# Attention with the score and value products ordered in groups of four steps instead of two

## The diff under test

The body of `attn_pe` goes over the 32 steps in groups of four instead of two. A group issues the late second half of `scores_k`, then four times both halves of `scores_q` and the halves of `scores_k` (sixteen score halves in all), and then `values` four times. Before, a group had eight score halves and `values` twice. Nothing else changes: the same products, the same banks, the same leads of 16 and 2 steps, the same semaphores and the same order on the other engines.

```diff
             def body(i, v0):
-                for x in range(0, 32, 2):
-                    more_k = v0 is None or v0 + x + BLEAD < NV
+                for x in range(0, 32, 4):
                     more_q = v0 is None or v0 + x + ALEAD < NV
                     scores_k(i, x + 1, 1)
-                    if more_q:
-                        scores_q(i, x + ALEAD, 0)
-                        scores_q(i, x + ALEAD, 1)
-                    if more_k:
-                        scores_k(i, x + BLEAD, 0)
-                        scores_k(i, x + BLEAD, 1)
-                    if more_q:
-                        scores_q(i, x + ALEAD + 1, 0)
-                        scores_q(i, x + ALEAD + 1, 1)
-                    if more_k:
-                        scores_k(i, x + BLEAD + 1, 0)
-                    values(i, x)
-                    values(i, x + 1)
+                    for y in range(4):
+                        if more_q:
+                            scores_q(i, x + ALEAD + y, 0)
+                            scores_q(i, x + ALEAD + y, 1)
+                        if v0 is None or v0 + x + BLEAD + y < NV:
+                            scores_k(i, x + BLEAD + y, 0)
+                            if y < 3:
+                                scores_k(i, x + BLEAD + y, 1)
+                    for y in range(4):
+                        values(i, x + y)
```

## The computation

```python
q = jnp.einsum('bsd,dhe->bshe', x, Wq) + bq
k = jnp.einsum('bsd,dhe->bshe', x, Wk) + bk
v = jnp.einsum('bsd,dhe->bshe', x, Wv) + bv
z = jnp.einsum('bqhd,bkhd->bhqk', q * scale, k)
a = jax.nn.softmax(z, axis=-1)
o = jnp.einsum('bhqk,bkhd->bqhd', a, v)
```

## Baseline

| what | before |
|---|---|
| median of three executions, us | 1365.4 |
| the profiled execution, us | 1364.35 |
| its span in the trace, us | 1362.5 |
| TensorE busy over the span | 85% |
| VectorE busy over the span | 53% |
| ScalarE busy over the span | 50% |
| granted TensorE clock in the middle of both attentions | 1.00 |
| TensorE busy from 250 to 300 us (in the first attention) | 49.74 of 50 us |
| VectorE busy in that stretch | 43.63 us |
| ScalarE busy in that stretch | 38.35 us |
| `reduce_max` (L687), 384 in all, mean | 1214 ns |
| exponential of one half (L626), 768 in all, mean | 602 ns |

### Its profile

The page is one execution under the profiler, slowest core; times in us unless marked ns, Lnnn a source line. Parts: engine busy times, 40 slices in busy tenths (PEclk is TensorE's granted clock), DMA queues, the critical chain, the costliest instruction groups (busy, mean ns, idle before and its releaser), DMA issues. The chain is left out here.

```text
span 1362.5 us, 23025 instructions
## 1 busy us (share of the span) xinstructions
PE 1156.6 (85%) x7632; PEld 671.9 (49%) x7632; DVE 715.8 (53%) x1251; ACT 686.8 (50%) x1335; POOL 268.8 (20%) x460
## 2 busy tenths in 40 slices
PE   3789999999983999757448999999998985699992
PEld 2453333333382888621225333333336665488882
DVE  2688888888443000046467888888851135100003
ACT  2457777777830333236035777777784221333330
POOL 4223110011002344210012311111101000444431
PEclk9989999999975999978669999999999995799997
DMA  7032222222013466410213222222201011466665
GB/s 104 2 46 36 37 36 32 32 32 35 2 47 96 150 189 196 124 31 9 61 46 47 28 34 36 35 35 35 35 2 36 1 47 47 140 195 192 194 186 167
DMA packets 63253, 96.63 MB, mean 71 GB/s; under 512 B 21132, under 2 KB 41236, under 8 KB 62932
## 3 DMA queue, kind: packets, MB, share of 16 engines
q1 hardware_dynamic: 55972, 81.32, 26.4%
q0 software_dynamic: 7040, 13.90, 3.7%
q10 hardware_dynamic: 176, 0.59, 0.1%
HBM read 63.36 MB, written 13.24 MB: 56 GB/s over the span
## 5 line engine op out<-in xcount | busy, mean ns | idle before, releaser
L687 DVE TENSOR_REDUCE arena<-PS 128x1 f32<-128x1024 f32 x384 | 453.2, 1214 | 63.6 <-PE PS L533 63.4
L626 ACT ACTIVATE arena<-PS 128x512 f32<-128x512 f32 x768 | 420.5, 602 | 125.6 <-PE PS L546 117.5
L546 PE MATMUL PS<-arena 99*128 99x512 bf16 x768 | 261.2, 382 | 6.5 <-ACT arena L626 3.6
L533 PE MATMUL PS<-arena 96*128 96x512 bf16 x768 | 230.9, 382 | 10.4 <-DVE arena L447 8.0
L558 PE MATMUL PS<-arena 128*32 128x256 f32 x3072 | 206.2, 385 | 0.0
L1070 DVE TENSOR_TENSOR arena<-PS,arena 128x384 f32<-128x384 f32 x34 | 18.9, 557 | 303.0 <-PE PS L1011 303.0
L546 PEld LDWEIGHTS PS<-arena 99*128 99x128 bf16 x768 | 72.2, 96 | 169.2 <-ACT arena L626 93.2
L1011 PE MATMUL PS<-arena 128*128 128x192 f32 x816 | 141.7, 330 | 1.6 <-DVE arena L1070 1.6
L1011 PEld LDWEIGHTS PS<-arena 128*128 128x128 f32 x816 | 131.7, 190 | 12.8 <-issue 12.8
L558 PEld LDWEIGHTS PS<-arena 128*32 128x32 f32 x3072 | 80.4, 109 | 111.9 <-ACT arena L626 56.5
L1049 ACT ACTIVATE arena<-PS,arena 128x256 f32<-128x256 f32 x204 | 78.0, 481 | 85.1 <-PE PS L1001 85.1
(11 more groups left out here) (168 smaller groups left out, 1077.5 us busy)
## 6 DMA issues: line engine op xcount, KB each, us to landing
arena<-in_moe_w SPq DMA_DIRECT2D x68, 576.0 KB, 4.4
arena<-arena SPq DMA_DIRECT2D x96, 96.0 KB, 2.7
arena<-arena SPq DMA_DIRECT2D x96, 64.0 KB, 2.7
arena<-yrows SPq DMA_DIRECT2D x12, 384.0 KB, 5.6
arena<-in_moe_b SPq DMA_DIRECT2D x34, 96.0 KB
arena<-arena SPq DMA_DIRECT2D x96, 32.0 KB, 2.3
arena<-arena SPq DMA_DIRECT2D x192, 1.5 KB
xrows<-arena SPq DMA_DIRECT2D x2, 1536.0 KB, 6.6
```

What stands on the lines that cost most here:

```text
L533: last = pe.matmul(PS[:, SQ_BANK[x % 2] + half, :], KQ[1][s][0:KA, qb * P:(qb + 1) * P], KQ[0][s][0:KA, half * 512:(half + 1) * 512], star ...
L546: pe.matmul(PS[:, bank, :], KQ[0][s][:, kb * P:(kb + 1) * P], KQ[1][s][:, half * 512:(half + 1) * 512], start=True, stop=True).then_inc(se ...
L626: act.activation(PR[:, x % 8, half * 512:(half + 1) * 512], PS[:, sk_slot(x, half)[0], :], ACT.Exp, scale=HD ** -0.5).then_inc(sem("k_take ...
L687: v.tensor_reduce(MX[:, s, qb:qb + 1], PS[:, SQ_BANK[x % 2]:SQ_BANK[x % 2] + 2, :].rearrange("p a b -> p (a b)"), AX, ALU.max)\
```

## Measured

Run time went up by 3.4%.

The kernel became slower: 1409.55 us (median of four executions, 1404.5 to 1418.14) against 1363.8 us before (the median now of four executions), a ratio of 1.0344 with a 95% interval of 1.0313 to 1.0376. The profiled execution took 1410.01 us, its span is 1408.2 us.

A forecast was written before the change was run, and what follows sets the result against it. TensorE limits the attention before; in groups of four, waiting on VectorE's two score tiles does. 63 us on 44 heads and 6 us on the last two heads of each attention: 1365 + 69 = 1434 us, range 1405 to 1458.

The forecast's parts named there:

- the loop: Attention, groups of four: TensorE's fourth tile write waits on VectorE's two score tiles; 6.02 us per turn in place of 5.68.
- The division: VectorE's division of a finished head, between first and second maximum of every second group, adds 1.02 us to that turn.
- What groups of four save: TensorE in the attention: half of the changes between bf16 and float32 saved, 0.25 us in 5.68.
- The end of the loop: After VectorE's two maxima (2.33 us), signal and weight load before TensorE's next fourth tile, about 0.24 us.
- the first part: From TensorE's write of a group's fourth tile until VectorE starts on the next tile: 3.45 us.
- A head before: Attention before the change: 4 × 2.84 us plus about a quarter of a microsecond, 11.62 us a head.
- the 63 I had for 44 heads: Heads that still have maxima to take: 13.06 us in place of 11.62, +1.44 us each on 44, 63 us.
- The 6 us for the last two heads of each attention: Last two heads of each attention: ScalarE runs out of its three banks in the same way, an estimated 6 us.
- The other side: VectorE's idle time absorbs the long run; TensorE stays the limit, 96 groups save 0.25 us each, 1341 us; faster: 0.05.

## Review

### Why the prediction was right

The change has TensorE issue the products with V of four steps in one run instead of two. The kernel before was limited by TensorE in the attention: a pair of steps took 2.84 us (one pair in four, with the division of a finished head, 3.22 us), with VectorE idle some 0.4 to 0.5 us in each. I said that groups of four spare TensorE half of the changes between bf16 score matmuls and float32 products, but that VectorE's two score tiles close a loop that is longer than what TensorE needs. I gave 1434 us, with a range of 1405 to 1458; the kernel took 1409.55, near the low end. The mechanism held. The two attentions grew by 50.7 us in the trace where I had said 69, and the other stages, for which I had forecast nothing, took 5.0 us less, so that the medians differ by 46 us. Those 5 us have nothing to do with my argument; without them the time would have been about 1415 us, within the range too.

**The main cause** is that loop. TensorE can write the fourth score tile of a group only when VectorE has taken the maximum of the second, and then has the products of four steps and two score halves to do before the next tile. In the trace it takes 3.48 us from that write until VectorE starts again, 1.2 to 1.3 us of it with no tile for VectorE; two maxima follow, and one turn of the loop, which is one group of four steps, takes 5.89 us where two pairs took 5.68. With maxima over half the scores and nothing else changed, the kernel in groups of four took 1356.0 us, 53.5 us less, while the same edit in groups of two brought 15 us. With half exponentials instead, ScalarE's work halved, it took 1401.5 us and the turns stayed at 5.89 and 6.93 us.

**The division.** I said that VectorE's division of a finished head falls between the first and second maximum of every second group, right on the loop, for 1.02 us. The trace shows turns of 5.89 and 6.92 us in alternation, 1.03 apart. With the division moved behind the fourth maximum the attentions gave back 39.6 of the 50.7 us that they had grown; in groups of two the same move gave 9 us, and with the move in both, groups of four stay 20 us behind in the attentions. In a sum for one head: the bare loop costs 2 × (5.89 − 5.68) = 0.42 us, the division on it 1.03, and 0.35 goes off, since before a head took 11.71 us and not the 11.36 of four pairs at 2.84. That makes 1.10 against 1.07 us measured. So in size most of the loss is the division, but it is the loop that makes it count.

**What groups of four save.** I put it at 0.25 us in 5.68. With the work of both other engines halved (maxima over half the scores, exponentials of half the columns) and the division moved, a group took 5.44 us, 0.24 less. The products of two steps took 1.00 us from the first to the next score half, those of four steps 1.86: so two more steps cost 0.86, and by that 0.14 goes with each return to scores. Entering the products costs 0.10 (0.31 us from the last score half to the first product, where scores follow each other at 0.21). The Trainium skill, page "TensorEngine Tiling (Array Packing)", section "Key Properties", says that a change of tiling mode drains TensorE; here full-width score matmuls alternate with products in 32-column strips, and the 0.24 us agree with that. No run separates it from the change of data type that comes at the same point.

**The sizes that were off.** These make up the 25 us between 1434.4 and 1409.55.

- The end of the loop, "about 0.24 us of signal and weight load", was too large. From VectorE's restart to the next write of a fourth tile the trace has 2.41 us (273.54 to 275.95), of which two maxima are 2.33, so 0.08. The matmul that had waited is shown as starting 0.01 us after its weight load (275.94 and 275.95) and not 0.21 us as in an unbroken run. With 0.03 more on the first part (3.48 for 3.45) a turn is 0.13 us shorter than I said.
- A head before was 11.71 us on average, not 11.62 (251.7 us for 86 pairs, or 21.5 heads, from 101.85 to 353.55), since the pair with the division takes 3.22 us; after, by the same count, 12.78 (274.7 us for 43 groups, from 98.51 to 373.23) and not 13.06. The difference is 1.07 us a head in place of 1.44, so 46 us of the 63 I had for 44 heads.
- The 6 us for the last two heads of each attention came as 4.7. Behind the last maxima, the last four groups took 20.47 us from block to block (373.23 to 393.70) where eight pairs took 18.14 (353.55 to 371.69), and this twice. ScalarE runs dry there, for up to 1.20 us in a group.
- The stages outside the attentions took 5.0 us less, 3.2 of it between the attentions at a granted clock of 0.87 in place of 0.70 in one stretch, and the time before, with one more execution, is 1363.8 us and not 1365.4.

**The other side** was that VectorE's slack takes up the burst and 1341 us come out. It had a chance of 0.05 from me. TensorE became the limit only with the work of both other engines halved and the division moved (1320.8 us, part of it from ScalarE's lighter work in the last heads). ScalarE's three banks would have stood in the way even with a faster VectorE: with half maxima alone, the turn without the division took 5.66 us, with TensorE waiting for ScalarE, nearly what two pairs take (5.68).

### What to carry to other kernels

When a stream that one engine issues in order serves two consumers through small rings of buffers, a longer run of work that feeds neither is paid from the buffers: add the time from the last write before the run to the consumer's next start, and the consumer's work on what it must free before that write can come again; if this exceeds the producer's own time, the gain in changeovers is lost. Then look what else the consumer does between two buffers of that loop: here a division of 1.02 us whose place cost little in short groups (9 us in the attentions) cost its full length in long ones (40 us), and it belongs where the consumer starves. Deeper rings would be the other remedy; here all eight PSUM banks were taken (four for VectorE's tiles, three for ScalarE, one for the output), so that wasn't to be had and wasn't tried.

The Trainium skill, page "Perfetto Trace Analysis", section "Optimization Strategy", says that a gap that repeats on the engine that should be saturated can mean too few SBUF or PSUM buffers for the next tile. The waits of 0.88 us of TensorE for VectorE, once a head, are such a gap.

### What the runs showed that I had not expected

- A matmul that has waited is shown as starting 0.01 us after its weight load starts, against 0.21 us in an unbroken run (275.94 and 275.95 in the kernel after). From the end of the maximum it waited for to that start there were 0.08 us.
- Stages that the change doesn't touch differ by several us between kernels: the part behind the second attention took 337 us before and after, but 342.5 us with the division moved in groups of four, at a granted clock of 0.83 instead of 1.00 in 10 us of it. So a difference of 5 us is better read from the stage than from the total.
- In the kernel before the division cost something too: its pair took 3.22 us instead of 2.84, and moving it behind the eighth maximum of a head made the kernel 0.47% faster (1356.9 us), without any other change.
